# Moving edge masks of a graph kernel from VectorE to ScalarE, with the node stage taken apart and three table buffers

**Trace summary.** How to read it: one execution, slowest core, us unless ns; L and a number is a source line. 1 busy time by engine, 2 the same in 40 slices (tenths; PEclk the granted TensorE clock), 3 DMA queues, 4 the chain that set the end, 5 groups by cost and what they waited for, 6 DMA issues and landing times.

```text
span 5087.4 us, 77868 instructions
## 1 busy us (share of the span) xinstructions
PE 4449.5 (87%) x24436; PEld 3379.5 (66%) x24436; DVE 3800.6 (75%) x9001; ACT 610.6 (12%) x1592; POOL 3759.0 (74%) x3477
## 2 busy tenths in 40 slices
PE   6888888988899899598999989999798999899986
PEld 5777777877788888365666666666465666566654
DVE  6565656555656556588888889898589998999996
ACT  1121212111221111000000010000000000000000
POOL 7777777776777776377777778775477777777774
PEclk9555556555555656799999999999799999999997
DMA  4565656555555567445555555555345555555553
GB/s 87 68 79 73 77 76 83 70 77 73 80 67 80 77 68 121 102 109 120 122 116 118 125 125 119 115 127 147 100 108 119 119 119 116 121 116 124 117 119 69
DMA packets 602845, 514.88 MB, mean 101 GB/s; under 512 B 328689, under 2 KB 511666, under 8 KB 602018
## 3 DMA queue, kind: packets, MB, share of 16 engines
q1 hardware_dynamic: 491586, 340.56, 30.9%
q0 software_dynamic: 110944, 170.63, 23.3%
HBM read 449.97 MB, written 60.89 MB: 100 GB/s over the span
## 4 chain that ended last, share of the span: by engine, by line
POOL 23%; PE 17%; issue 9%; DVE 7%; DMA 2%; ACT 1%; SPq 0%; POOLq 0%; DVEq 0%
POOL b_ring L1392 20%; PE b_ps L1568 10%; POOL b_x_ring L1402 3%; PE b_ps L1585 3%; DVE b_acc L2187 1%; DVE b_ring L2200 1%; DVE b_hot L1936 1%; DMA b_agg<-b_agg_tab 1%; PE b_ps L1447 1%; DVE b_a_sb L2028 1%; PE b_ps L1630 1%; DVE b_a_sb L2026 1%; PE b_ps L1432 1%; PE b_ps L1425 0%; PE b_ps L1440 0%
## 5 line engine op out<-in xcount | busy, mean ns | idle before, releaser
L1392 POOL DMA_INDIRECT b_ring<-b_m_tab,b_src_idx x1568 | 1886.2, 1203 | 656.2 <-issue 565.8
L1568 PE MATMUL b_ps<-b_a_sb,b_m_sb 128*96 128x512 bf16 x8232 | 1923.0, 386 | 167.7 <-DVE b_acc L2187 89.6
L1372 POOL DMA_INDIRECT b_ring<-x_rows,b_src_idx x1563 | 1500.0, 960 | 509.4 <-issue 478.3
L1568 PEld LDWEIGHTS b_ps<-b_a_sb,b_m_sb 128*96 128x96 bf16 x8232 | 1003.7, 125 | 889.2 <-DVE b_acc L2187 128.9
L2187 DVE TENSOR_TENSOR b_acc<-b_ps,b_acc 96x512 f32<-96x512 f32 x1316 | 899.2, 683 | 167.8 <-PE b_ps L1568 110.8
L1472 PEld LDWEIGHTS b_ps<-b_w2a_sb,b_hT 97*128 97x128 f32 x3126 | 649.6, 304 | 383.2 <-issue 258.9
L1472 PE MATMUL b_ps<-b_w2a_sb,b_hT 97*128 97x96 f32 x3126 | 720.7, 401 | 204.1 <-ACT b_hT L1780 105.6
L1483 PE MATMUL b_ps<-b_ring,b_hot 128*128 128x96 f32 x3126 | 691.7, 391 | 2.1 <-issue 1.1
L1483 PEld LDWEIGHTS b_ps<-b_ring,b_hot 128*128 128x128 f32 x3126 | 651.6, 304 | 3.1 <-issue 1.7
L2200 DVE SCALAR_TENSOR_TENSOR b_ring<-b_ring,b_keep_b 128x96 f32<-128x96 f32 x1456 | 461.5, 317 | 87.9 <-DMA b_ring<-b_m_tab,b_src_idx 49.4
L1402 POOL DMA_INDIRECT b_x_ring<-b_m_tab,b_x_idx x336 | 371.5, 1106 | 102.5 <-issue 102.5
(11 more groups left out here) (179 smaller groups left out, 3725.4 us busy)
## 6 DMA issues: line engine op xcount, KB each, us to landing
b_low_in<-b_low_tab SPq DMA_DIRECT2D x336, 512.0 KB
b_ea_sb<-b_ea SPq DMA_DIRECT2D x112, 256.0 KB
b_ring<-b_m_tab,b_src_idx POOLq DMA_INDIRECT x1568
b_ring<-x_rows,b_src_idx POOLq DMA_INDIRECT x1563
b_agg<-b_agg_tab SPq DMA_DIRECT2D x42, 336.0 KB
b_m_tab<-b_m_out SPq DMA_DIRECT2D x28, 504.0 KB
b_agg_tab<-b_rows_out SPq DMA_DIRECT2D x224, 48.0 KB
b_m_tab<-b_m_sb SPq DMA_DIRECT2D x28, 336.0 KB, 3.7
```

The source lines that it names most:

```text
L1372: pool.indirect_dma_start(ring[:, s, t, :], None, x_rows, bass.IndirectOffsetOnAxis(src_idx[:, s, t:t + 1], 0)).then_inc(gathered0[s][t // ...
L1392: pool.indirect_dma_start(ring[:, u, t, :], None, m_tab[ph - 1], bass.IndirectOffsetOnAxis(src_idx[:, u, t:t + 1], 0)).then_inc(gathered1[ ...
L1568: mm = nc.tensor.matmul(ps_cell[cell_bank(cell)][0:D, :].rearrange("p (s n) -> p s n", s=ND), m3_sb[:, j, part3, :], a_sb[:, g % ABUF, h, ...
```

**Timings so far.**

- time, median of 3 runs: 5091.73 us (5052.39 to 5120.97)
- profiled execution, time and span: 5089.39 us, 5087.4 us
- busy over the span: PE 87%, PEld 66%, DVE 75%, ACT 12%, POOL 74%
- granted TensorE clock, mean of the span: 0.80 of full speed
- DMA: 514.88 MB, 101 GB/s

**Computes.**

```python
msg = ((relu(edge_attr @ W1.T + b1)) @ W2.T + b2) * x[src]
x = layernorm(x + relu(x @ Ws.T + bs + segment_sum(msg, dst) @ Wn.T + bn))

def sage_pool(x):                       # run twice, with own weights
    m = relu(x @ Wp + bp)
    agg = segment_max(m[src], dst)
    agg = where(isfinite(agg), agg, 0)
    return x @ Ws + agg @ Wn + b
h = l2norm(relu(sage_pool(x)))
h = l2norm(sage_pool(h))
out = layernorm(x + h)
```

**Change tried.**

- The near half of each mask is no longer `is_equal` on VectorE but two activations on ScalarE, `Abs(low - row - 1)` and then `Relu(1 - that)`, the same 0/1 values for whole numbers. In the chunks whose number in the round leaves 1 when divided by 3 (four of 13) the far half is made so too. VectorE keeps the far half of the other nine.
- ScalarE's body has the masks between its small copies, by cell part.
- Pieces of the node stage move by a cell part: `node_second`, `sum_up`, `x_hots` on VectorE, `nodes_turned` on TensorE ahead of the last cell part and `nodes_used` behind it; the loads of the node stage are issued ahead of the table loads of unit 2.
- The last unit's nine cells are parted 2, 2, 2, 3 instead of 3, 3, 2, 1. `low_in` has three buffers instead of two; `sq` is dropped for `t1`. In the sum phase `full_places` moves behind the messages.

```diff
-LBUF = 2
+LBUF = 3
 CELL_PARTS = [3, 3, 2, 2]
+LAST_PARTS = [2, 2, 2, 3]
+def far_by_scalar(g):
+    return g % CHUNKS % 3 == 1
...
 # SyncE
-                    sp.wait_ge(far_made, g - LBUF + 1)
+                    sp.wait_ge(far_made, far_by_vector(g - LBUF))
...
+                if u == 2 and later:
+                    load_nodes(J - 1)
+                    sp.wait_ge(rows_stored, (J * K + base + 1) * 16 + 32)
+                    load_sums(J - 1)
                 for p in unit_chunks(u):
...
-                if u == 2 and later:
-                    load_nodes(J - 1)
-                    load_sums(J - 1)
...
 # TensorE
+                if u == U and later and ph == 1:
+                    pe.wait_ge(o_used, J + node_base)
+                    nodes_turned(J - 1)
                 dense(J, u, 3)
...
                 if u == U and later and ph == 1:
-                    pe.wait_ge(o_used, J + node_base)
-                    nodes_turned(J - 1)
                     nodes_used(J - 1)
...
 # ScalarE
+            def near_mask(g):
+                n = len(chunk_cells(g)) * P
+                to = a_sb[:, g % ABUF, 0, :, 0:n]
+                act.wait_ge(low_loaded[g % LBUF], 16 * (g // LBUF + 1))
+                if g >= ABUF:
+                    act.wait_ge(cell_ready, cells_through(g - ABUF))
+                by_far = sum(1 for i in range(g) if far_by_scalar(i))
+                nc.scalar.activation(to, low_in[:, g % LBUF, :, 0:n], ACT.Abs, bias=minus_low[:, 0:1]).then_inc(distance_ready, 1)
+                if far_by_scalar(g):
+                    far = a_sb[:, g % ABUF, 1, :, 0:n]
+                    nc.scalar.activation(far, low_in[:, g % LBUF, :, 0:n], ACT.Abs, bias=minus_far[:, 0:1]).then_inc(distance_ready, 1)
+                    act.wait_ge(distance_ready, g + by_far + 2)
+                    nc.scalar.activation(far, far, ACT.Relu, bias=one_col[:, 0:1], scale=-1.0)
+                else:
+                    act.wait_ge(distance_ready, g + by_far + 1)
+                nc.scalar.activation(to, to, ACT.Relu, bias=one_col[:, 0:1], scale=-1.0).then_inc(near_made, 1)
...
             def body_max(J, u):
                 later, n = not is_int(J, 0), J * U + turn * U + u
+                near_masks(J, u, 0)
+                if u == U and later:
+                    first_root(J - 1)
                 if u:
                     copy_held(n - 1)
                 elif later:
-                    x_rows(J - 1)
+                    x_turned_back(J - 1)
                 if u == U - 1 and later:
                     sums_turned(J - 1)
-                if u == U and later:
-                    first_root(J - 1)
+                near_masks(J, u, 1)
                 if u:
                     copy_heads(n - 1)
+                elif later:
+                    x_ends(J - 1)
                 if u < U:
+                    near_masks(J, u, 2)
                     copy_row(n)
-                if u == U and later:
-                    if ph == 2:
-                        second_root(J - 1)
-                    else:
-                        nodes_turned(J - 1)
-                        nodes_used(J - 1)
+                elif later and ph == 2:
+                    second_root(J - 1)
+                    near_masks(J, u, 2)
+                elif later:
+                    nodes_turned(J - 1)
+                    near_masks(J, u, 2)
+                    nodes_used(J - 1)
+                else:
+                    near_masks(J, u, 2)
+                near_masks(J, u, 3)
...
 # VectorE
-        def masks(g):
+        def far_mask(g):
...
-            v.tensor_scalar(a_sb[:, g % ABUF, 0, :, 0:n], low_in[:, g % LBUF, :, 0:n], near_row[:, 0:1], None, ALU.is_equal
-                            ).then_inc(near_made, 1)
             v.tensor_scalar(a_sb[:, g % ABUF, 1, :, 0:n], low_in[:, g % LBUF, :, 0:n], far_row[:, 0:1], None, ALU.is_equal
                             ).then_inc(far_made, 1)
...
-                    if cell == chunk_cells(g - ABUF)[-1] and g < 2 * BT * CHUNKS:
-                        masks(g)
+                    if cell == chunk_cells(g - ABUF)[-1] and g < 2 * BT * CHUNKS and not far_by_scalar(g):
+                        far_mask(g)
...
                 else:
+                    if later:
+                        node_second(J - 1)
                     x_keeps(J)
                 cells(J, u, 2)
...
-                    if later:
-                        node_second(J - 1)
-                    x_hots(J)
+                    sum_up(J, n - 1, u - 1)
                 cells(J, u, 3)
                 if u < U:
                     steps(J, u, n, 3)
...
+                    x_hots(J)
                 if u == 0 and later:
                     x_carry(J - 1)
-                if u:
+                if 0 < u < U:
                     sum_up(J, n - 1, u - 1)
```

More of the change, by code:

```diff
@@ L826, with far_by_vector @@
 CELL_PARTS = [3, 3, 2, 2]
+LAST_PARTS = [2, 2, 2, 3]
+assert U * sum(CELL_PARTS) + sum(LAST_PARTS) == CELLS
 assert NBLK % 2 == 0
 def cells_of(u, part):
-    at = u * sum(CELL_PARTS) + sum(CELL_PARTS[:part])
-    return range(at, min(at + CELL_PARTS[part], CELLS))
+    at = u * sum(CELL_PARTS) + sum((CELL_PARTS if u < U else LAST_PARTS)[:part])
+    return range(at, at + (CELL_PARTS if u < U else LAST_PARTS)[part])
 def chunk_cells(g):
     return range(g % CHUNKS * CQ, min((g % CHUNKS + 1) * CQ, CELLS))
+def far_by_scalar(g):
+    return g % CHUNKS % 3 == 1
+def far_by_vector(g):
+    return sum(1 for i in range(g + 1) if not far_by_scalar(i))
 def cells_through(g):
@@ L928, in build_by_batch @@
     keep_b = sb("keep_b", [P, 2, BG])
-    iota_i = sb("iota_i", [P, P], I32)
     iota1 = sb("iota1", [P, P])
@@ L933, in build_by_batch @@
     far_row = sb("far_row", [P, 1])
-    near_row = sb("near_row", [P, 1])
+    minus_low = sb("minus_low", [P, 1])
+    minus_far = sb("minus_far", [P, 1])
+    one_col = sb("one_col", [P, 1])
     hot = sb("hot", [P, 2, BG, P])
@@ L958, in build_by_batch @@
     t2 = sb("t2", [P, C, D])
-    sq = sb("sq", [P, C, D])
     stat = sb("stat", [P, 3, C])
@@ L977, in build_by_batch @@
     with ExitStack() as early:
+        iota_i = sb("iota_i", [P, P], I32, early)
         rel = sb("rel", [P, BNB, BG], F32, early)
@@ L1073, in build_by_batch @@
     low_stored, low_loaded = sem("b_low_stored"), [sem(f"b_low_loaded{i}") for i in range(LBUF)]
-    near_made, far_made = sem("b_near_made"), sem("b_far_made")
+    distance_ready, near_made, far_made = sem("b_distance_ready"), sem("b_near_made"), sem("b_far_made")
     places_ready, comp_ready, comp_copied, xidx_ready, x_stored = (sem("b_places_ready"), sem("b_comp_ready"), sem("b_comp_copied"),
@@ L1346, in sync_program @@
                 load_runs(0)
-                for g in range(LBUF, ABUF + LBUF):
+                for g in range(2, ABUF + LBUF):
                     load_low(g)
@@ L1561, in dense @@
                         pe.wait_ge(near_made, g + 1)
-                        pe.wait_ge(far_made, g + 1)
+                        pe.wait_ge(far_made, far_by_vector(g))
                     for h in range(2):
@@ L1822, in body_sums, with near_masks @@
                     copy_low(d)
+            def near_mask(g):
[14 more added lines that the diff above has]
+                nc.scalar.activation(to, to, ACT.Relu, bias=one_col[:, 0:1], scale=-1.0).then_inc(near_made, 1)
+            def near_masks(J, u, part):
+                for p in unit_chunks_done(u, part):
+                    g = (J + turn) * CHUNKS + p + ABUF
+                    if g < 2 * BT * CHUNKS:
+                        near_mask(g)
             def copy_held(n):
@@ L1834, in copy_row, with x_turned_back @@
                 nc.scalar.activation(pass_row[:, :], ps_chain[0:D, ROW], ACT.Copy).then_inc(row_copied, 1)
-            def x_rows(F):
+            def x_turned_back(F):
                 for i in range(ND):
@@ L1839, in x_rows, with x_ends @@
                     nc.scalar.activation(flat(x_ring[:, i * XT:(i + 1) * XT, :]), ps_x[i][:, 0:XT * D], ACT.Copy).then_inc(x_copied, 1)
+            def x_ends(F):
                 act.wait_ge(acc_turned, F + (turn + 1))
@@ L1849, in body_max @@
                 elif later:
-                    x_rows(J - 1)
+                    x_turned_back(J - 1)
                 if u == U - 1 and later:
                     sums_turned(J - 1)
-                if u == U and later:
-                    first_root(J - 1)
+                near_masks(J, u, 1)
                 if u:
                     copy_heads(n - 1)
+                elif later:
+                    x_ends(J - 1)
                 if u < U:
+                    near_masks(J, u, 2)
                     copy_row(n)
-                if u == U and later:
-                    if ph == 2:
-                        second_root(J - 1)
-                    else:
-                        nodes_turned(J - 1)
-                        nodes_used(J - 1)
+                elif later and ph == 2:
```

(22 more changed lines are left out.)

**Predicted.** GpSimd's gathers, stretched by VectorE's masks, were taken to bound the maximum phases, with TensorE next; 8 us less over 28 rounds gives 220 us, the 2,200 us sum phase unchanged. Forecast 4,870 us, range 4,770 to 5,010 us.

**After the run.** Faster: a run takes 3.4% less time than it did.

| | before | after |
|---|---|---|
| median | 5083.86 us | 4906.11 us |
| runs | 4, 5052.39 to 5120.97 | 4, 4891.2 to 4944.38 |
| ratio, 95% interval | | 0.9659 (0.9568 to 0.975) |
| span of the profiled execution | 5087.4 us | 4942.6 us |
| busy DVE / ACT / POOL / PE | 75 / 12 / 74 / 87% | 71 / 48 / 71 / 89% |

What follows compares the result with a forecast made beforehand.

Steps and rivals of the forecast that it cites:

- GpSimd sets the round: Maximum phases: GpSimd never waits for work; 68 gathers of 1.20 us plus 0.30 us issue need 102 us a round.
- The stretch of gathers by masks: Gathers meeting VectorE masks take 2.20 us, not 0.95; moving 17 of 26 masks cuts GpSimd's round from 102 to 91.5 us.
- TensorE's floor of 90.5 us: Maximum phases: TensorE comes next after GpSimd, busy 90.5 us a round, and the round stays above that.
- It is not lightened: TensorE's busy time of 90.5 us a round is not reduced by the change; only its waits get shorter.
- 94.5 us a round, 220 us in all: Maximum phases: each round takes 94.5 us, 8 us less, which makes 220 us over 28 rounds.
- ScalarE has room: ScalarE can take 17 masks a round, two passes of 1.9 us each: 62 us beside the 9 us of today.
- The way to the other side: In-order ScalarE delays copies and masks: two or three 3 us waits a round, 5,310 us; slower by over 2%, chance 0.06.

**Why the prediction held in its time and not in its main reason.**

**What made the kernel faster.** Before the change two limits stood almost level. One was GpSimd, whose gathers were lengthened by VectorE's masks: it needed 101.9 us a round in the first maximum phase and 100.4 us in the second. The other was the loop of TensorE and VectorE, each waiting for the other: it took 104.6 us in the first phase, and 99.6 us in the second once gathers were left out. Lifting either alone brought at most 0.9%: with all masks left on VectorE and only the order changed the kernel took 0.9983 of before; with 8 of 68 gathers a round left out of the kernel before, 0.9906. Both of these together gave 0.9823. The change lifts both limits and takes more off the loop, 0.9659.

In the first maximum phase the new order of the node stage frees TensorE (105.5 to 100.7 us a round with GpSimd out of the way: busy 97.0 to 93.7 us, and the rest is shorter waits), and the moved masks let GpSimd follow (it needed 103.6 us with the masks on VectorE). In the second phase the new order brings nothing, and the moved masks work on both sides: VectorE is busy 10.3 us less a round (92.6 to 82.3), which takes the loop from 100.3 to 94.1 us with the new order and 8 gathers less in both kernels, and GpSimd's need falls from 103.9 to 92.2 us.

**"GpSimd sets the round": this step failed in the first phase.** The prediction read it from the lack of waits: GpSimd's idle time was 0.30 us of issue before each gather and nothing else. That shows an engine that is never stopped, not one that the others wait for. The chains of waits of the kernel before (the work that ended last, followed back from each piece to what released it), over the whole rounds of the first phase (2403.5 to 3446 us) and of the second (3817.9 to 4724.8 us), tell them apart:

```profile
by line: PE b_ps L1568 39.9%; PE b_ps L1585 10.6%; issue 7.8%; DVE b_hot L1936 4.2%; DVE b_ring L2200 4.1%; DVE b_acc L2187 4.0%; DMA b_agg<-b_agg_tab 3.8%; PE b_ps L1447 3.7%; DVE b_a_sb L2028 2.9%; PE b_ps L1630 2.6%; DVE b_a_sb L2026 2.4
...
by line: POOL b_ring L1392 67.0%; issue 21.1%; POOL b_x_ring L1402 11.7%; POOLq L1389 0.1%; POOLq L1114 0.1%; POOLq L1390 0.1%; POOLq L1396 0.0%; POOLq L1399 0.0%; POOLq L1400 0.0%
```

A count over the same rounds says it too: before the change GpSimd began 696 gathers in ten rounds of the first phase, 69.6 a round where 68 are needed. One gather took 1042.5 / 696 = 1.498 us with its issue, a round 101.9 us, and the round lasted 104.3: GpSimd was gaining on the others. Only in the second phase (906.9 / 614 x 68 = 100.4 us in a round of 100.8) was it at its limit, with the loop of TensorE and VectorE close behind. After the change the second phase shows again no waits of GpSimd, and yet 941.9 / 695 x 68 = 92.2 us for a round of 94.2; leaving 8 gathers a round out of the changed kernel left its rounds at 100.4 and 94.1 us.

**The stretch of gathers by masks: right in kind.** A gather took 0.95 us alone, 2.20 us beside a pair of masks and 1.76 us beside one; the mean fell from 1198 to 1060 ns, and GpSimd's need in the second phase from 100.4 to 92.2 us, forecast 91.5. The Trainium skill, "SBUF — State Buffer", section "Who interferes with whom", has the mechanism: VectorE's `tensor_scalar` can take the port pair that it shares with GpSimd for the whole instruction, and the other then blocks fully; the gathers beside masks agree with it. What the stretch costs in time depends on the other limit. In the changed kernel it costs next to nothing: nine more masks a round and nine pieces of other VectorE work of about the same length made it equally slow, 98.9 and 98.8 us a round in the second phase. With the new order and all masks on VectorE it does cost: GpSimd set the rounds of 103.6 and 103.9 us there, and with 8 gathers a round left out they fell to 100.7 and 100.3 us, 0.9983 to 0.9823 of before. From there to the 0.9655 of the changed kernel with the same gathers left out it is VectorE's time, as GpSimd is out of the way in both. So of what the moved masks bring once the order is new, about half is GpSimd's and half VectorE's, by ratios that are each known to about half a per cent.

**TensorE's floor of 90.5 us: mis-sized.** It came from a window that reached over the end of the first maximum phase. In whole rounds before the change TensorE was busy 95.0 us in the first phase and 91.5 us in the second. VectorE's time came from the same window: 87 us a round falling to 75 were forecast, 92.0 and 92.6 falling to 81.7 and 82.3 were measured. "It is not lightened" also missed: busy time fell by 1.9 us a round in each phase. The granted clock of those windows rose from 0.96 and 0.97 to 0.98 and 0.99. Before the change TensorE idled 1.91 and 1.06 us in the node stage, and the matmuls behind it ran at a granted clock of 0.50, 1.2 GHz: eight node products took 2.93 us. After the change it came to them without idling, at 1.00, 2.4 GHz, and they took 1.47 us.

**94.5 us a round, 220 us in all.** The second phase came to 94.1 us, as forecast; the first only to 100.2. In whole rounds that is 14 x 4.4 + 14 x 6.6 = 154 us, where 220 were forecast; the profiled executions differ by 145 us and the medians by 178 us. So the term that was mis-sized is the first phase's: the node stage's new order, which made nearly all of the gain there, had no number of its own in the forecast, and about 8 us were put down to shorter gathers in both phases alike. That the total still came close is in part luck: the rounds of one phase fell by 4.4 us and of the other by 6.6, each with its own cause. What holds the first phase is 3.5 us more TensorE work than in the second (93.1 against 89.6 us busy) and three waits of TensorE. The longest, over its ten rounds:

```profile
PE b_ps L1582 <- DVE b_acc L2242: 32.0, 10, 3.2
PE b_ps L1582 <- issue: 23.6, 10, 2.4
...
PE b_ps L1461 <- ACT b_self_out L1786: 12.6, 10, 1.3
```

The first stands behind four instructions that split the node table into three parts on VectorE (3251.06 to 3254.57 us in one round), which run in the middle of the cells. The second is, by the times, a mask that comes late from ScalarE; it is not among TensorE's waits in the kernel with all masks on VectorE. In the timeline of TensorE and ScalarE the cells go on as the last pass ends (3316.89 + 1.99 = 3318.88):

```profile
3311.04 2.02 ACT L1847 ACTIVATE b_a_sb<-b_low_in,b_minus_low 128x2048 bf16<-128x2048 bf16 x1
...
3316.89 1.99 ACT L1855 ACTIVATE b_a_sb<-b_a_sb,b_one_col 128x2048 bf16<-128x2048 bf16 x1
```

```profile
3318.98 4.17 PE L1582 MATMUL b_ps<-b_a_sb,b_m_sb 128*96 128x512 bf16 x12 [2.36 <-issue]
```

**ScalarE has room: right.** The forecast was 62 us of masks a round; in the second phase ScalarE was busy 69.2 us a round instead of 6.6, 62.6 more.

**The way to the other side was real.** The rival outcome, a slower kernel, was to come from ScalarE working in order: copies that TensorE needs stand late behind masks. With the masks moved but the node stage in the old order, two buffers, and ScalarE's node copies behind the masks, TensorE stood 11.2 us a round for one such copy and the kernel was slower by 2.6%. The change avoids it: its node copy stands ahead of the masks, with cells on TensorE meanwhile. The third table buffer takes 1.0 to 1.4 us off a round.

**What stays open.** Nine extra pieces of VectorE work a round, some 6 us, made the rounds of the changed kernel 4.0 and 4.7 us longer, so VectorE's time counts there for 0.65 to 0.8 us of round a microsecond. Yet in the first phase the kernel with all masks on VectorE, the new order and fewer gathers, with more VectorE work still (busy 92.0 us a round), had rounds of 100.7 us, shorter than the 104.2 us with a part of the masks on ScalarE and the extra work. Adding work to VectorE and adding it back from ScalarE are not the same there. The late mask of ScalarE (2.4 us) is gone in the one and present in the other, and TensorE is busy 93.7 us a round in the one and 94.7 in the other; together that is about the difference, but no run removes the late mask alone, so it is argued, not shown. Nor is it known why the new order with all masks on VectorE lengthens the gathers of the second phase from 1.17 to 1.22 us. And doubled masks lengthened GpSimd's need by 2.4 us a round, where 5.5 were expected from single ones; why is not known.

**What to carry to other kernels.**

An engine without waits is a limit only if it keeps just the pace of the round: divide the window by its count of instructions, multiply by what a round needs, and compare with the round; read the chain of waits of each phase by itself. Where several engines are above 85%, take work off one suspected limit by itself (here, leave gathers out) before crediting a change to it. Limits at nearly the same height hide each other: here the new order alone brought nothing, the moved masks in the old order a loss, and both together 3.4%. When long work goes to an engine that so far only made short copies, put the copies that others wait for ahead of it.

**What the runs showed of the hardware beyond what was expected.**

- A ScalarE pass over bf16 in SBUF took 1.99 us for 2048 columns and 0.71 us for 512: 0.83 ns a column, and about 0.3 us fixed. The Trainium skill, "ScalarE: Activation LUTs", section "Step-by-step: what each stage is for", gives 0.833 ns an element whatever the function; these rows agree.
- Waits in the node stage cost TensorE more than their length: behind idle times of 1.91 and 1.06 us the granted clock was 0.50 in the kernel before, where it was 1.00 after the change, and the same eight matmuls took 2.93 us instead of 1.47 us, the 18 cell matmuls that followed 5.49 us instead of 4.05 us.
